# A graph attention layer and a masked transformer layer on eight cores: last unit in halves by the parts of o_t, ScalarE square roots for the last two deviations, five warming products fewer in the head, and the order of work that goes with it

## The chip, the cores and the metric

The kernel runs on the 8 cores of one Trainium2 chip. Each core takes 8 of the 64 batch items; there is no exchange between cores. The metric is the device time of the slowest core in microseconds.

## What is computed

For each of 64 items x of 128 tokens by 256 features (float32), with one adjacency matrix `adj` (128 by 128):

```
h  = max(layernorm(x), 0)
x1 = x + elu(softmax(leaky_relu(s1_i + s2_j) * adj) @ (h W) + beta * h W)      # s1, s2 = (h W) a1, (h W) a2
h1 = max(layernorm(x1), 0)
q, k, v = h1 @ w_qkv            # 8 heads of 32 features
o  = softmax(q k^T / sqrt(32), -inf where adj == 0) @ v
o  = o @ w_proj + b_proj
out = x1 + o + layernorm(o) * gamma + ln_beta
```

## The kernel before

The work unit is one item, u = 0 to 7. Two items form a group g = u // 2, and q, k and v are made for a group at a time. Every engine (TensorE as `pe`, ScalarE as `act`, VectorE as `dve`, GpSimd as `pool`, and the queue of transfers as `sp`) runs a list of calls that is written out by hand, and waits for counts of semaphores. Tables at the top, such as `P_TURNS = turns((0, 0), (0, 1), ...)`, give for each unit the count at which its step is done, so they repeat the order of the calls; tables such as `Z_POOL`, `Z_DVE`, `O_T_ACT`, `O_T_DVE` say which engine does a step, and `..._BANK` tables which of the eight PSUM banks takes a result. An engine never runs a call ahead of one that stands before it.

The steps of one unit, with the names used later:

- head: statistics and moments of x (`layer_stats(0, u)`, `layer_moments`), centring (`centred`), the turn of z by TensorE (`z_turn(0, u)`), `h_copy`, the graph product `gat_product` (L367), `hw_copy` (L734), the turn of the second sum `s2_turn`, `leaky`, `e0_masked`, `negate_max_0`, `p0_exp` (L744), `inverse_0`, `p0_scale`, `p0_turn`, `p0_t_copy`, `att0`, `h_exp`, `elu_low` and `elu_high`, which give x1. Then again statistics, `inverse_std` (the power -1/2 on GpSimd), `norm`, `z_turn(1, u)`, `h_high` and `h_low`: the two parts of h1 from which q, k and v come in three products each (L320, 12 instructions for one of q, k and v of a group).
- middle: `scores(u)` (L447), `maxima(u, s)` on VectorE (L1016, masks and takes the least), `p_exp(u, s)` on ScalarE (L776), `half_inverse`, `p_norm` on GpSimd, the turn `p_turn(u, s)` (L458), `p_t_copy(u, s)` (L784 on ScalarE), the product with v `av(u)` (L475), `o_t_copy(u)`, and `proj(u)`: a bias product (L491) and the products with w_proj (L497). s is one of two halves of the 8 heads, four heads each.
- end: `layer_stats(2, u)` (L931), `layer_moments(2, u)`, `centre`, `residual`, then on GpSimd `add_eps`, `inverse_std` (L1298), `scale_y`, `add_residual` and the store by the queue. Units 6 and 7 differ: p is not scaled before its turn; the inverse sums are spread (`inv_spread`), turned (`inv_turn`, L486) and multiplied in after av (`normalise`, L1055). For unit 7 `result` on VectorE (L1074) takes the place of `scale_y` and `add_residual`, and ScalarE starts its store (L799).

In the kernel before, half s of p holds heads of both parts c of o_t: two of the first 128 rows and two of the last. So `av(u)`, which fills part c = 0 and part c = 1 of one bank, waits for both p_t copies:

```
for s in range(HALF):
    ... wait for the p_t copy of (u, s)
for c in range(C):
    for j in range(HC):
        ... matmul(bk[AV_BANK[u]][j*HD:(j+1)*HD, c*N:(c+1)*N], v of head c*HC+j, p_t[:, j*C+c, :])
```

`keep_warm(bank, n)` (L503) issues n products of 128x512 in bfloat16 on zeros. Their result is never read. The kernel has 17 of them, all in the head.

## Time and profile before

| | us |
|---|---|
| median of the runs | 80.23 (79.8 to 80.48) |
| the profiled execution | 79.97 |
| its span on the slowest core | 78.2 |
| spans of the 8 cores | 77.2 to 78.2 |
| TensorE busy | 71.1 |
| VectorE busy | 62.9 |
| ScalarE busy | 55.9 |
| GpSimd busy | 53.8 |

The profile is of one execution on the slowest core. Between span and time lie 1.8 us outside the program's first and last instruction. Busy times of neighbouring instructions of an engine can overlap a little (one begins while the last one drains), so the distance from start to start is often 0.05 to 0.1 us less than the duration shown.

### The profile page before, as it was taken

To read this page: it belongs to the slowest core of one execution; us is meant where nothing else is said; L and a number is where in the kernel's file an instruction comes from. 1 tells how busy PE (TensorE), PEld (TensorE's weight loads), DVE (VectorE), ACT (ScalarE), POOL (GpSimd) and SP (SyncE) were. 2 spreads that over 40 slices of the span, in tenths; PEclk is the share of its full clock that TensorE was granted. 3 is DMA by queue.
4 is the path that set the end of the run, shared out by engine and by line. 5 is a ranking of instruction groups with operands and counts; after the bars stand their busy time and mean duration, and the time that the engine had idled before them with its cause. 6 is when DMAs were issued, how large, how long until landed. Compare 5 with 4: busy or idle time off the path is not lost.

```text
span 78.2 us, 2070 instructions; the slowest of 8 cores (77.2 to 78.2 us)
## 1 busy us (share of the span) xinstructions
PE 71.1 (91%) x637; PEld 56.7 (73%) x637; DVE 62.9 (81%) x299; ACT 55.9 (71%) x217; POOL 53.8 (69%) x99
## 2 busy tenths in 40 slices
PE   3999999999979999999999999999999999998600
PEld 1355886878656896989989988689888779955400
DVE  3083496659979899999999989999879899986670
ACT  0325239999989987499999997999922999952000
POOL 5253049770799768959967799656999598937850
PEclk9999999999999999999999999999999999999975
DMA  0999933441000000000000000000001101120111
GB/s 0 259 203 230 283 132 126 64 66 26 4 0 0 0 0 0 0 0 13 0 0 0 4 0 0 8 0 0 4 8 67 68 1 67 67 73 6 67 67 67
DMA packets 3525, 3.87 MB, mean 50 GB/s; under 512 B 310, under 2 KB 3258, under 8 KB 3514
## 3 DMA queue, kind: packets, MB, share of 16 engines
q1 hardware_dynamic: 2676, 3.02, 14.4%
q10 hardware_dynamic: 838, 0.72, 3.0%
q8 instruction: 5, 0.08, 0.4%
q14 instruction: 6, 0.05, 0.2%
HBM read 2.69 MB, written 1.05 MB: 48 GB/s over the span
## 4 chain that ended last, share of the span: by engine, by line
PE 72%; ACT 13%; DVE 4%; issue 3%; POOL 3%; POOLq 1%; ACTq 0%
PE bank L320 21%; PE bank L503 8%; ACT p L776 7%; PE bank L458 7%; PE score L447 6%; PE bank L367 6%; PE bank L497 4%; PE bank L397 4%; PE bank L361 4%; PE bank L475 3%; ACT p L744 2%; PE bank L338 1%; ACT p_t L784 1%; PE bank L491 1%; PE bank L386 1%
## 5 line engine op out<-in xcount | busy, mean ns | idle before, releaser
L776 ACT ACTIVATE p<-masked,neg_max 128x128 f32<-128x128 f32 x64 | 24.9, 398 | 1.4 <-DVE neg_max L1016 1.4
L1323 POOL TENSOR_TENSOR p<-p,inv_sum 128x512 f32<-128x512 f32 x12 | 12.6, 1050 | 4.1 <-DVE inv_sum L1030 4.1
L1016 DVE CUSTOM_DVE_ANT_0 masked<-score,mask_add 128x128 f32<-128x128 f32 x64 | 14.3, 287 | 0.2 <-PE score L447 0.2
L776 ACT ACTIVATION_READ_ACCUMULATOR p<-masked,neg_max 128x1 f32 x64 | 12.6, 197 | 0.0
L1298 POOL TENSOR_TENSOR rstd<-var_eps,minus_half 128x1 f32<-128x1 f32 (+1 forms) x18 | 11.0, 608 | 0.9
L1285 POOL TENSOR_TENSOR var_eps<-moments,eps 128x1 f32<-128x1 f32 (+1 forms) x18 | 4.2, 231 | 9.3 <-DVE moments L937 8.9
L320 PE MATMUL bank<-h_hi,wq_lo 128*128 128x256 f32 x32 | 9.6, 301 | 0.1
L320 PE MATMUL bank<-h_lo,wq_hi 128*128 128x256 f32 x32 | 9.0, 281 | 0.0
L320 PE MATMUL bank<-h_hi,wq_hi 128*128 128x256 f32 x32 | 9.0, 281 | 0.0
L458 PE MATMUL bank<-ident,p 128*128 128x128 f32 x60 | 8.4, 274 | 0.0
L497 PE MATMUL bank<-wp,inv_t 128*128 128x256 f32 x32 | 8.2, 379 | 0.0
L503 PE MATMUL bank<-warm 128*128 128x512 bf16 x16 | 6.6, 538 | 1.2 <-DVE warm L1077 1.2
L458 PEld LDWEIGHTS bank<-ident,p 128*128 128x128 f32 x60 | 6.8, 141 | 0.5 <-issue 0.2
L367 PE MATMUL bank<-wx,h 128*128 128x258 f32 x28 | 7.0, 380 | 0.0
L320 PEld LDWEIGHTS bank<-h_hi,wq_lo 128*128 128x128 f32 x32 | 6.0, 189 | 0.7 <-issue 0.5
L320 PEld LDWEIGHTS bank<-h_lo,wq_hi 128*128 128x128 f32 x32 | 6.1, 190 | 0.0
L784 ACT ACTIVATE p_t<-bank 128x512 f32<-128x512 f32 x10 | 5.6, 591 | 0.7 <-PE bank L458 0.6
L320 PEld LDWEIGHTS bank<-h_hi,wq_hi 128*128 128x128 f32 x32 | 6.1, 189 | 0.0
L447 PE MATMUL score<-k,q 32*128 32x128 f32 x128 | 5.8, 296 | 0.0
L497 PEld LDWEIGHTS bank<-wp,inv_t 128*128 128x128 f32 x32 | 5.5, 190 | 0.4
L367 PEld LDWEIGHTS bank<-wx,h 128*128 128x128 f32 x28 | 5.2, 190 | 0.8
L447 PEld LDWEIGHTS score<-k,q 32*128 32x128 f32 x128 | 4.3, 185 | 1.6 <-issue 1.0
(130 smaller groups left out, 192.5 us busy)
## 6 DMA issues: line engine op xcount, KB each, us to landing
out_dram<-exp_h SPq DMA_DIRECT2D x7, 128.0 KB, 1.7
wq<-in_L_gnn_w_qkv_dram SPq DMA_DIRECT2D x1, 768.0 KB, 9.1
xs<-in_x_dram SPq DMA_DIRECT2D x2, 256.0 KB, 6.3
xs<-in_x_dram SPq DMA_DIRECT2D x2, 128.0 KB, 3.5
wx<-in_L_gnn_W_dram ACTq DMA_DIRECT2D x1, 256.0 KB, 4.0
xs<-in_x_dram ACTq DMA_DIRECT2D x1, 256.0 KB, 8.6
wp<-in_L_gnn_w_proj_dram SPq DMA_DIRECT2D x1, 256.0 KB, 2.7
lnb<-in_L_gnn_ln_beta_dram SPq DMA_DIRECT2D x1, 128.0 KB, 3.6
```

The source lines that it names most:

```text
L320: mm = pe.matmul(dst, lhs(i, c), rhs(j, c), start=(n == 0), stop=(n == 3 * C - 1))
L367: mm = pe.matmul(bk[HW_BANK[u]][:, first:last], h[g][:, c, b * N:(b + 1) * N], wx[:, c, first:last], start=(c == 0), stop=(c == C - 1))
L447: mm = pe.matmul(bk[j][:, c * N:(c + 1) * N], q[g][rows, c, tok], k[g][rows, c, tok], start=True, stop=True)
L458: mm = pe.transpose(dst[:, i, :], p[u % NP][:, s * HC + i, :], ident[:, :])
L497: mm = pe.matmul(dst, o_t[u][:, c * N:(c + 1) * N], wp[:, c, :], start=False, stop=(c == C - 1))
L503: pe.matmul(bk[bank][:, :], warm[:, 0:P], warm[:, :], start=True, stop=True)
L776: ins = act.activation(p[u % NP][:, at, :], masked[u % 2][:, at, :], ACT.Exp, scale=-1.0, bias=neg_max[u][:, s, j, c:c + 1], accum_out=sum ...
L784: act.activation(p_t[u % NP][:, s * HC:(s + 1) * HC, :], heads(bk[PT_BANK[u, s]])[:, :, :], ACT.Copy).then_inc(p_t_act, 1)
L1016: ins = dve.tensor_tensor_reduce(masked[u % 2][:, s * HC + j * C + c, :], src[:, j, c, :], mask_add[:, :], 1.0, HIGHEST, ALU.add, ALU.min, ...
L1285: pool.tensor_tensor(var_eps[k][g][:, cols], moments[k][g][:, cols, 1], eps[:, cols], ALU.add).then_inc(eps_added[k], 1)
L1298: pool.tensor_tensor(rstd[k][g][:, cols], var_eps[k][g][:, cols], minus_half[:, cols], ALU.pow).then_inc(rstd_ready[k], 1)
L1323: pool.tensor_tensor(dst, dst, inv.unsqueeze(3).broadcast_to([P, HC // HALF, C, N]), ALU.mult).then_inc(p_normed, 1)
```

## The change

Four things change together.

1. Half s of p now holds the four heads of part s of o_t (heads 4s to 4s+3), in p, p_t, the sums and the maxima. `av(u)` waits for the copy of part c just ahead of the products of part c. For unit 7 `av`, `normalise` and `proj` are cut into halves by c, in banks of their own.
2. The deviations of units 6 and 7 come from ScalarE: `deviation_of(u)` is the square root of variance plus epsilon, and `inverse_deviation(u)` its reciprocal on VectorE. `sqrt_set()` makes a first square root of a constant earlier, with which the table of that function is loaded. `add_eps` and `inverse_std` of units 6 and 7 on GpSimd go.
3. The warming products of the head are 12 and no longer 17.
4. All orders, the engines of some steps and the banks are new. Centring of unit 2 and 7 goes to GpSimd, `norm` of units 1, 6 and 7 to VectorE and of unit 3 to GpSimd; p0_scale 0, 5 and 6 go to GpSimd and 1 to ScalarE; the o_t copies are on VectorE except that of unit 4; ScalarE copies q of groups 0 and 1, k of group 1, v of groups 1 and 2, VectorE the rest (before: ScalarE q of 2, k of 0, 1 and 3); `v_product(0)` stands ahead of `scores(0)` and `v_product(3)` ahead of `scores(6)`.

The core of the diff:

```diff
-            for c in range(C):
-                for j in range(HC):
-                    hh = c * HC + j
-                    ... p_t[u % NP][:, j * C + c, :] ...
+            def av_products(u, c, bank):
+                ... wait for P_T of (u, c)
+                for j in range(HC):
+                    hh = c * HC + j
+                    mm = pe.matmul(bank[j * HD:(j + 1) * HD, c * N:(c + 1) * N], v[g][:, b, hh * HD:(hh + 1) * HD],
+                                   p_t[u % NP][:, hh, :], start=True, stop=True)
...
+            def proj_half(u, c):
+                dst = bk[PROJ_BANK[u]][:, 0:D]
+                if c == 0:
+                    pe.matmul(dst, pick[:, :], bias_parts[:, :], start=True, stop=False)
+                wait_o_t((u, c))
+                mm = pe.matmul(dst, o_t[u][:, c * N:(c + 1) * N], wp[:, c, :], start=False, stop=(c == C - 1))
...
+            def sqrt_set():
+                act.wait_ge(pool_const, 1)
+                act.activation(first_sqrt[:, :], eps[:, 0:1], ACT.Sqrt)
+            def deviation_of(u):
+                act.wait_ge(moments_ready[2], MOMENTS[2][u])
+                act.activation(deviation[g][:, b:b + 1], moments[2][g][:, b, 1:2], ACT.Sqrt, bias=eps[:, 0:1])
...
+            def inverse_deviation(u):
+                dve.wait_ge(deviation_ready, DEVIATIONS[u])
+                dve.reciprocal(rstd[2][g][:, b:b + 1], deviation[g][:, b:b + 1])
...
             p_exp(7, 1)
-            p_t_copy(7, 0)
-            inv_copy(7)
-            p_t_copy(7, 1)
+            p_t_copy(6, 0)
+            p_t_copy(7, 0)
+            sqrt_set()
+            inv_copy(7)
+            p_t_copy(7, 1)
+            deviation_of(6)
+            deviation_of(7)
```

TensorE in the head, from the end of the turn of w to the first graph product, before (`warm` are the warming products, `z0` and `z1` the centred units, `hw1` the product of unit 1):

```order
L503 MATMUL bank6<-warm 128x512 [waits pool_const]
L503 MATMUL bank6<-warm 128x512
L361 MATMUL bank6<-ident,z0 128x128 [waits z_dve0]
L361 MATMUL bank6<-ident,z0 128x128
L329 MATMUL bank5<-ident,a_sb 128x2 [waits pool_const,a_loaded]
L329 MATMUL bank5<-ident,a_sb 128x2
L503 MATMUL bank4<-warm 128x512 x2
L361 MATMUL bank4<-ident,z1 128x128 [waits z_dve0]
L361 MATMUL bank4<-ident,z1 128x128
L346 MATMUL bank5<-a_t,w_t 128x2 [waits w_t_ready,a_t_ready]
L346 MATMUL bank5<-a_t,w_t 128x2 x3
L353 MATMUL bank4<-beta_row,ones_row 128x1 [waits beta_loaded,ones_ready,h_ready]
```

and after:

```order
L360 MATMUL bank6<-ident,z0 128x128 [waits z_dve0,pool_const]
L360 MATMUL bank6<-ident,z0 128x128
L328 MATMUL bank5<-ident,a_sb 128x2 [waits pool_const,a_loaded]
L328 MATMUL bank5<-ident,a_sb 128x2
L528 MATMUL bank4<-warm 128x512
L360 MATMUL bank4<-ident,z1 128x128 [waits z_dve0]
L360 MATMUL bank4<-ident,z1 128x128
L345 MATMUL bank5<-a_t,w_t 128x2 [waits w_t_ready,a_t_ready]
L345 MATMUL bank5<-a_t,w_t 128x2 x3
L352 MATMUL bank4<-beta_row,ones_row 128x1 [waits beta_loaded,ones_ready,h_ready]
L366 MATMUL bank5<-wx,h0 128x258 [waits h_ready,wa_ready]
```

Two warming products ahead of z 0 and two ahead of the first graph product are gone, and one of two ahead of z 1.

TensorE a little later, from the second graph product on, after (`z2` now comes from GpSimd and stands ahead of `hw0`, the s2 turn of unit 0; before, it came from VectorE):

```order
L366 MATMUL bank4<-wx,h0 128x258 [waits h_ready,beta_ready]
L366 MATMUL bank4<-wx,h0 128x258
L385 MATMUL bank5<-ident,hw1 128x128 [waits hw_ready]
L360 MATMUL bank6<-ident,z3 128x128 [waits z_dve0]
L360 MATMUL bank6<-ident,z3 128x128
L360 MATMUL bank7<-ident,z2 128x128 [waits z_pool0]
L360 MATMUL bank7<-ident,z2 128x128
L385 MATMUL bank4<-ident,hw0 128x128 [waits hw_ready]
L360 MATMUL bank5<-ident,z4 128x128 [waits z_dve0,leaky_ready]
L360 MATMUL bank5<-ident,z4 128x128
```

ScalarE from the last exponentials on, before:

```order
L776 ACTIVATE p2,sums6<-masked0,neg_max6 128x128 [waits p_turned,max_ready]
L776 ACTIVATE p2,sums6<-masked0,neg_max6 128x128 x3
L776 ACTIVATE p3,sums7<-masked1,neg_max7 128x128 [waits p_turned,max_ready]
L776 ACTIVATE p3,sums7<-masked1,neg_max7 128x128 x3
L784 ACTIVATE p_t2<-bank4 128x512 [waits av_done,p_turned]
L776 ACTIVATE p3,sums7<-masked1,neg_max7 128x128 [waits p_turned,max_ready]
L776 ACTIVATE p3,sums7<-masked1,neg_max7 128x128 x3
L784 ACTIVATE p_t3<-bank6 128x512 [waits av_done,p_turned]
L792 ACTIVATE inv_t7<-bank6 128x256 [waits inv_turned]
L784 ACTIVATE p_t3<-bank4 128x512 [waits av_done,p_turned]
L799 DMA out_0_dram<-exp_h7 128x256 [waits dve_out_ready]
```

and after:

```order
L793 ACTIVATE p3,sums7<-masked1,neg_max7 128x128 [waits p_turned,max_ready]
L793 ACTIVATE p3,sums7<-masked1,neg_max7 128x128 x3
L793 ACTIVATE p3,sums7<-masked1,neg_max7 128x128 [waits p_turned,max_ready]
L793 ACTIVATE p3,sums7<-masked1,neg_max7 128x128 x3
L801 ACTIVATE p_t2<-bank6 128x512 [waits av_done,p_turned]
L801 ACTIVATE p_t3<-bank2 128x512 [waits av_done,p_turned]
L810 ACT_TABLE_LOAD
L810 ACTIVATE first_sqrt<-eps 128x1 [waits pool_const]
L819 ACTIVATE inv_t7<-bank2 128x256 [waits inv_turned]
L801 ACTIVATE p_t3<-bank3 128x512 [waits av_done,p_turned]
L815 ACTIVATE deviation3<-moments2_3,eps 128x1 [waits moments_ready2] x2
```

The copy of (6, 0) moved behind the last exponentials, and a table load stands between the copies of unit 7.

VectorE at the end, after (`inv_t7` is the normalising of unit 7, `z3` and `exp_h3` residual and centring of unit 3, `rstd2_3` the inverse deviation of a unit of group 3):

```order
L958 BN_STATS stats2_1<-bank7 128x6 [waits proj_done]
L1080 TENSOR_TENSOR inv_t6<-bank4,inv_t6 128x256 [waits inv_t_dve,av_done]
L964 BN_AGGR moments2_1<-stats2_1 128x2 [waits stats_ready2]
L1112 TENSOR_TENSOR z2<-bank5,xs1 128x256 [waits x1b_ready,proj_done]
L1089 TENSOR_TENSOR inv_t7<-bank6,inv_t7 128x128 [waits inv_t_act,av_done]
L1105 SCALAR_TENSOR_TENSOR exp_h3<-bank7,moments2_1,gamma 128x256 [waits moments_ready2]
L958 BN_STATS stats2_3<-bank4 128x6 [waits proj_done]
L1089 TENSOR_TENSOR inv_t7<-bank7,inv_t7 128x128 [waits inv_t_act,av_done]
L964 BN_AGGR moments2_3<-stats2_3 128x2 [waits stats_ready2]
L1112 TENSOR_TENSOR z6<-bank4,xs3 128x256 [waits x1b_ready,proj_done]
L1105 SCALAR_TENSOR_TENSOR exp_h6<-bank4,moments2_3,gamma 128x256 [waits moments_ready2]
L1094 RECIPROCAL rstd2_3<-deviation3 128x1 [waits deviation_ready]
```

Before, unit 3 was finished well ahead of this place; now its residual, statistics and centring stand between the steps of units 6 and 7.

## Rows read from the trace of the kernel before

**Rows 1.** the profile's page: busy us of each engine, share of the span, instructions.
```profile
PE 71.1 (91%) x637; PEld 56.7 (73%) x637; DVE 62.9 (81%) x299; ACT 55.9 (71%) x217; POOL 53.8 (69%) x99
```

**Rows 2.** busy us by stretch: PE, PEld, DVE, ACT, POOL; granted clock; DMA share, GB/s.
```profile
40.00:50.00 10.00, 10.00 (x139) 9.03 (x138) 9.61 (x49) 9.55 (x44) 8.38 (x11) 1.00 0.01 2
...
70.00:74.00 4.00, 3.21 (x28) 1.97 (x26) 2.73 (x9) 0.72 (x2) 3.26 (x7) 1.00 0.11 37
```

**Rows 3.** timeline of TensorE in the head; its second row from the chain of waits.
```profile
1.18 3.60 PE L503 MATMUL bank<-warm 128*128 128x512 bf16 x8 [1.18 <-DVE warm L1077]
...
5.88 0.85 PE bank L503 x2
...
9.19 0.59 PE L503 MATMUL bank<-warm 128*128 128x512 bf16 x2
...
9.62 1.91 PE L367 MATMUL bank<-wx,h 128*128 128x258 f32 x8
...
23.61 0.59 PE L393 MATMUL bank<-ident,p 128*128 128x128 f32 x2 [0.71 <-ACT p L750]
...
25.67 0.36 PE L320 MATMUL bank<-h_hi,wq_lo 128*128 128x256 f32 x1
```

**Rows 4.** the same timeline, ScalarE and GpSimd in the head.
```profile
3.13 1.28 ACT L715 ACT_TABLE_LOAD   x1 [3.13 <-issue]
...
10.69 0.48 ACT L734 ACTIVATE hw<-bank,rstd 128x258 f32<-128x258 f32 x1 [1.65 <-PE bank L367]
...
14.31 0.40 ACT L744 ACTIVATE p<-e,neg_max 128x128 f32<-128x128 f32 x1
...
11.82 1.14 POOL L1303 TENSOR_SCALAR z<-xs,moments 128x256 f32<-128x256 f32 x1 [0.69 <-DVE moments L937]
```

**Rows 5.** chain of waits in order of time, middle: start us, us, engine and line.
```profile
55.74 0.44 PE bank L458 x4
...
56.18 1.42 PE bank L320 x12
...
57.60 0.12 PE bank L491
...
57.72 0.86 PE bank L497 x4
...
58.59 0.66 PE score L447 x16
```

**Rows 6.** timeline of VectorE, first maxima of units 0 and 6; a group of copies.
```profile
L1006 DVE COPY v<-bank 128x512 f32<-128x512 f32 x3 | 2.1, 689 | 0.2 <-PE bank L320 0.2
...
31.36 0.29 DVE L1016 CUSTOM_DVE_ANT_0 masked<-score,mask_add 128x128 f32<-128x128 f32 x1 [0.20 <-PE score L447]
...
59.31 0.29 DVE L1016 CUSTOM_DVE_ANT_0 masked<-score,mask_add 128x128 f32<-128x128 f32 x1
```

**Rows 7.** timeline of ScalarE and chain: copies and exponentials of the last units.
```profile
60.44 1.08 ACT L784 ACTIVATE p_t<-bank 128x512 f32<-128x512 f32 x2 [0.17 <-PE bank L458]
...
61.41 0.40 ACT L776 ACTIVATE p<-masked,neg_max 128x128 f32<-128x128 f32 x1
...
66.89 1.55 ACT p L776 x8
```

**Rows 8.** timeline of all engines in the tail.
```profile
71.45 0.64 PE L475 MATMUL bank<-p_t,v 128*32 128x128 f32 x16
...
72.17 0.42 DVE L1055 TENSOR_TENSOR inv_t<-bank,inv_t 128x256 f32<-128x256 f32 x1
...
72.87 1.03 PE L497 MATMUL bank<-wp,inv_t 128*128 128x256 f32 x4
...
73.93 0.43 DVE L931 BATCH_NORM_STATS2 stats<-bank 128x6 f32<-128x256 f32 x1 [0.62 <-PE bank L497]
...
75.51 0.48 DVE L1074 SCALAR_TENSOR_TENSOR exp_h<-exp_h,rstd,z 128x256 f32<-128x256 f32 x1 [0.22 <-POOL rstd L1298]
...
76.03 0.35 ACTq L799 DMA_DIRECT2D out_dram<-exp_h  x1
```

## What the change should do, before it ran

> **What bounds the kernel now.** I read the page first, then the busy time in stretches, the chain of waits, and last the timeline of each engine in the head, in the middle and in the tail. The page shows TensorE busy in 91% of the span [rows 1]. That figure alone decides nothing, because the stretch from 40 to 50 us shows 10.00 of 10 us on TensorE, 9.61 on VectorE and 9.55 on ScalarE [rows 2]: three engines are full together, so work taken from one of them shows only as far as the other two follow. From 70 us on TensorE is busy in 3.21 of 4 us and ScalarE in 0.72 [rows 2]: here one unit after another runs through a chain of short dependent steps. So there are three stages: a head up to the first q product at 25.67 us [rows 3], a middle up to the exponentials of unit 6 at 61.41 us [rows 7], and a tail.
>
> **The profiled execution.** Its time is 79.97 us, its span 78.2 us. The sums below are made against these. The median of the runs shown is 80.23 us, 0.26 us above that execution, and I add this at the end.
>
> **Part 1: the head.** Before, two warming products stand ahead of the first turn of z and take 0.85 us of the chain, from 5.88 us on; two more stand ahead of the first graph product from 9.19 us and cost 0.43 us (that product starts at 9.62 us) [rows 3]. The eight at the start took 3.60 us, 0.45 us each, those at 9.19 us about 0.22 us each: the lower and the upper level of the clock [rows 3]. After, the two ahead of z 0 and the two ahead of the first graph product are gone, and one of two ahead of z 1. That is 0.85 + 0.43 + about 0.2 = 1.5 us. The inputs of these steps are there in time, since z 0 and z 1 are made from loads that came early, and the copy of w_t by ScalarE is next. It ends about 0.6 us after the turn of w, so not all 0.85 us is got back on that path. I take 1.3 us: the first hw copy would start at 9.4 instead of 10.69 us [rows 4].
>
> Part of it is lost again. Centring z 2 moves from VectorE to GpSimd, where the same operation took 1.14 us (11.82 us) [rows 4], and it stands behind the addition of epsilon and the power for units 2 and 3. TensorE now has turn z 2 ahead of the s2 turn of unit 0, so leaky 0 on ScalarE waits too. I work its place out: moments 2 and 3 at about 9.5 us, the power done at 10.6, z 2 at 11.8, leaky 0 at 12.3, and after two h copies and wq_high the first exponential of the graph softmax near 13.7 us. Before it starts at 14.31 us, with one hw copy more ahead of it (0.48 us long) [rows 4]. The lead is down to about 0.25 us there. From there to the q product ScalarE is short of one scaling of p0 and of one leaky ahead of h_high of units 1 and 0, about 0.35 us each, and VectorE of two centrings, of the two elu parts of unit 3 and of one statistics, against one norm more. I take the lead at the q product as 1.0 us: start at 24.7 us instead of 25.67.
>
> **Part 2: the middle.** The v product of group 0 now stands ahead of scores 0. It is 12 instructions, 1.42 us [rows 5]. So scores 0 comes 1.42 - 1.0 = 0.4 us later than before in spite of the lead; the first maxima on VectorE, which in the kernel before start at 31.36 us [rows 6], are then at 31.3 to 31.8 us; VectorE reaches them by its own queue at about 31.3, and I count from 31.36. From there to scores of unit 6 I count on both engines.
> - TensorE, from the q product to scores 6: one v product more (group 3 moves here from the tail, +1.42), two p turns less (2 x 0.44), one projection less (0.12 + 0.86) [rows 5]: -0.44 us. Scores 6 would start at 58.59 - 1.0 - 0.44 = 57.15 us.
> - VectorE, from the first maxima (31.36) to those of unit 6 (59.31), 27.95 us [rows 6]: one copy of 128x512 of q, k or v less and one p_t copy less (0.69 us long [rows 6], about 0.6 from start to start), one statistics and one residual less, one o_t copy more and two norms more; these are operations on 128x256, 0.43 us long as in [rows 8], and I take 0.40, 0.33, 0.45 and 0.37 us from start to start: -0.6 - 0.6 - 0.4 - 0.33 + 0.45 + 0.75 = -0.7 us. Maxima of unit 6 start at 58.6 us if VectorE keeps its few idle moments, and at 57.9 us if only TensorE bounds.
>
> VectorE is the later of the two, so I take 58.6 us. Four maxima take about 0.85 us and the first exponential of unit 6 starts at 59.55 us instead of 61.41 us [rows 7]. Before, ScalarE was not free then: it waited for av of unit 4, then made three copies ahead of it (two of them 1.08 us [rows 7]). Of the gain of 1.86 us this order gives some back. Between the start of p_exp(6, 1) and the end of p_exp(7, 1) stand four groups of exponentials of 1.55 us each [rows 7] and, before, two copies (o_t 5 and p_t, about 0.75 us); after, three p_t copies of 0.48 us: 6.2 + 1.45 = 7.65 instead of 6.95 us. The last exponential so ends at 67.25 instead of 68.4 us, **1.15 us earlier**. The p_t copies of (2, 0), (5, 1) and (6, 1) are covered only while their turns on TensorE come first; each stalls ScalarE directly if not.
>
> **Part 3: the tail, from the last exponential (E) on.** Before, statistics of unit 7 start at 73.93 us, E + 5.5, the last operation at 75.51 us, E + 7.1, and the store at 76.03 us [rows 8].
> - The halves. av 0.64 us and normalising 0.42 us become second halves of about 0.35 and 0.25 us; the projection (1.03 us, behind its bias product) [rows 8] leaves one half, 0.5 us, behind the last normalised half, unless the two halves stand together at the end: proj_half(7, 0) follows av_half(7, 1) and fills the time of that normalisation. Taken alone -0.3 - 0.2 - 0.5 = -1.0 us.
> - The load of the square root's table. The load at the start took 1.28 us [rows 4]. It stands behind the p_t copy (7, 0) and ahead of inv_copy(7). ScalarE: p_t copies (6, 0) and (7, 0) to E + 0.95, load to E + 2.25, first square root E + 2.4, inv_copy(7) to E + 2.75, p_t copy (7, 1) to E + 3.3. Before av of the last half TensorE has to do proj(6), which ends at about E + 3.6. So the load is hidden, with 0.3 us to spare. The Trainium skill, "ScalarE: Activation LUTs", section "What ACT_TABLE_LOAD costs", states a drain of about 1.38 us on top of the load, 2.66 us in all, for each switch. By that rule p_t copy (7, 1) would end at E + 4.7 us and the cover is gone; our row has the load alone, and its next instruction waited for TensorE anyway, so the trace neither bears out nor excludes it. It is a rival below.
> - VectorE. Behind the last exponential it has, more than before, inv_copy(6), residual, statistics, moments and centring of unit 3, because unit 3 is now late (AV order 1, 0, 4, 2, 5, 3): about 0.45 + 0.35 + 0.4 + 0.1 + 0.45 = 1.75 us, and the second half and a reciprocal, 0.25 us. The last half of normalising so ends at E + 4.5, proj_half(7, 1) at E + 5.25, but moments 6, residual 6, centre 6 and inverse_deviation(6) hold VectorE to E + 5.65. Statistics of unit 7 start there, at 0.15 us later than before: the gain of the halves is used up by VectorE's queue.
> - The deviation. Before, the last operation waited 0.22 us, until GpSimd's power had come [rows 8]; residual and centring of unit 7 lie beside it. Now the square root lies beside the same two, but the reciprocal stands behind them on VectorE, about 0.15 us. From statistics to the last operation 1.55 instead of 1.58 us: nothing.
>
> Sum of the tail: +0.1 us. **Total: -1.15 + 0.1 = -1.05 us**, 78.9 us against 79.97, 79.2 us against the median. TensorE's path alone would give -1.75 us, so I take a little more than the sum, -1.15: **79.1 us**.
>
> **The rivals.**
> 1. *The lead is used up on the way* (79.4 to 80.4 us, middle 79.9). The engines are full together [rows 2]; a new order with a wait of 0.2 us at four or five places on VectorE or ScalarE loses the 1 us. For it: my count of the middle keeps the idle time of before. Chance 0.18.
> 2. *The table switch costs 2.66 us.* Then p_t copy (7, 1) is 1.1 us late behind proj(6), and the rest of the chain with it, but the queue on VectorE hides 0.15: 79.1 + 0.95 = 80.05 us. The page named above says so; chance 0.10.
> 3. *The head's clock falls* (slower). With the products gone TensorE idles from about 10.2 to 11.8 us, waiting for z 2; before, no wait of the head is that long once products run. If the products of 11.8 to 16 us then run at 0.45 us where they ran at 0.22 [rows 3], about 2 us of products take 2 us more: 79.1 + 1.9 = 81.0 us. It decides when that gap alone is enough to bring the lower level. The Trainium skill, "TensorE: Matmul & The Clock Gate", Part 1, has an array that was little busy fall to half rate. Against it: before, TensorE waited 0.71 us ahead of the p0 turns at 23.61 us [rows 3] and went on at the upper level. Chance 0.12.
> 4. *p_norm(3, 1) on GpSimd is late.* It stands behind scale_y(0) now, and p_turn(3, 1) and with it the last exponentials wait for it: 1.0 to 2.5 us, middle 80.9 us. Chance 0.08.
>
> **How the numbers follow.** The forecast's case, 77.9 to 79.6 us, has 0.52. About 1% (0.8 us) is what a measurement of this kernel can tell from no change, so faster means below 79.4 us: 0.50 of the forecast's case and 0.05 of rival 1, together 0.55. Within 1%, 79.4 to 81.0: 0.02 of the forecast's case, 0.13 of rival 1, 0.10 of rival 2, 0.03 of rival 3 and 0.02 of rival 4, together 0.30. Slower: 0.09 of rival 3 and 0.06 of rival 4, 0.15. The range 77.9 to 80.5 us takes in the forecast's case (its lower end the path of TensorE alone with some head gain more) and rivals 1 and 2, about 0.8.
>
> **What would show it.** Part 1: the first hw copy near 9.4 us, z 2 on GpSimd ending near 11.8 us, the first q product near 24.7 us. Part 2: maxima of unit 6 near 58.6 us, the last exponential ending near 67.3 us. Part 3: a gap of about 1.3 us for the table on ScalarE and none on TensorE behind it; statistics of unit 7 directly behind the reciprocal of unit 6 with no idle time of VectorE. It is wrong if the products of 12 to 16 us take 0.2 us more each, if the q product is not earlier, or if ScalarE waits for more than 0.5 us between the exponentials of units 6 and 7.

## The result, and the profile after

| | before | after |
|---|---|---|
| median of the runs, us | 80.08 (79.8 to 80.48) | 79.0 (78.58 to 79.21) |
| profiled execution, us | 79.97 | 79.1 |
| its span, slowest core | 78.2 (core 1) | 77.2 (core 7) |
| spans of the 8 cores | 77.2 to 78.2 | 75.5 to 77.2 |

The ratio is 0.9857, with an interval of 0.9819 to 0.9894: faster, by 1.1 us. The forecast was 79.1 us. Most kernels below have some slow executions, in which one or more cores end over 1% late: the medians in the table of the experiments include them, the ratios and mean spans leave them out (of no_sqrt four of nine executions are left, of z2_beta four of six), and the traces of power_early, before_less_warm and z2_beta are of such an execution, from which the rows shown are of cores that were not late. The page of the kernel after, busy time by engine, answers to [rows 1]:

```profile
PE 70.2 (91%) x632; PEld 56.9 (74%) x632; DVE 62.4 (81%) x304; ACT 57.3 (74%) x218; POOL 53.9 (70%) x96
```

The shares hardly moved, as a rate over all stages would. The list of cores tells more: span and mean granted clock, after.

```profile
core 1: 76.4 us, clock 0.988
...
core 7: 77.2 us, clock 0.973
```

Before, the eight cores ended within 1.0 us. Now one core ends 0.6 us behind the next one, and its clock is the lowest. So core 1, the core of the rows before, is compared with itself, and core 7, which sets the time, separately.

Core 1 after, timelines of TensorE, ScalarE, GpSimd and VectorE, in answer to [rows 3, 4, 6]. (GpSimd's row holds two units: z 2 is its first half and takes until 11.15 us.)

```profile
7.97 2.01 PE L366 MATMUL bank<-wx,h 128*128 128x258 f32 x8
...
9.15 0.48 ACT L754 ACTIVATE hw<-bank,rstd 128x258 f32<-128x258 f32 x1 [1.23 <-PE bank L366]
...
10.00 2.27 POOL L1353 TENSOR_SCALAR z<-xs,moments 128x256 f32<-128x256 f32 x2
...
11.20 0.44 PE L360 MATMUL bank<-ident,z 128*128 128x128 f32 x2 [0.89 <-POOL z L1353]
...
24.41 0.47 PE L319 MATMUL bank<-h_hi,wq_lo 128*128 128x256 f32 x1
...
30.80 0.28 DVE L1042 CUSTOM_DVE_ANT_0 masked<-bank,mask_add 128x128 f32<-128x128 f32 x1
...
57.31 0.29 DVE L1042 CUSTOM_DVE_ANT_0 masked<-bank,mask_add 128x128 f32<-128x128 f32 x1
```

The graph product starts 1.65 us earlier than in [rows 3], the first hw copy 1.5 us, the q product 1.3 us, the maxima of unit 6 two microseconds (59.31 before). On this core the last exponential ends at 66.07 us instead of 68.42.

The tail, core 7 after: first ScalarE and VectorE of the last steps, then TensorE, in answer to [rows 8]:

```profile
67.28 1.25 ACT L801 ACTIVATE p_t<-bank 128x512 f32<-128x512 f32 x2
...
68.55 1.28 ACT L810 ACT_TABLE_LOAD   x1
...
69.84 0.20 ACT L810 ACTIVATE first_sqrt<-eps 128x1 f32<-128x1 f32 x1
...
71.97 1.03 PE L521 MATMUL bank<-wp,inv_t 128*128 128x256 f32 x4
...
72.88 0.15 DVE L1094 RECIPROCAL rstd<-deviation 128x1 f32<-128x1 f32 x1
73.04 0.43 DVE L958 BATCH_NORM_STATS2 stats<-bank 128x6 f32<-128x256 f32 x1
...
73.72 0.29 ACT L815 ACTIVATE deviation<-moments,eps 128x1 f32<-128x1 f32 x1 [1.12 <-DVE moments L964]
...
74.32 0.15 DVE L1094 RECIPROCAL rstd<-deviation 128x1 f32<-128x1 f32 x1
...
74.53 0.48 DVE L1119 SCALAR_TENSOR_TENSOR exp_h<-exp_h,rstd,z 128x256 f32<-128x256 f32 x1
```

The table load stands alone, and the next ScalarE instruction starts 0.01 us behind its end. The statistics of unit 7 follow the reciprocal of unit 6 with no idle time. The two halves of the projection stand directly behind each other (the row of 71.97 us, 1.03 us long) and end at 73.00 us, where that reciprocal ends too (73.03): two paths tie there.

To tell the stages apart I read the same five starts from the timeline of each core and took the mean over the eight. E is the end of the last exponential, "last" the start of the last operation.

| mean over 8 cores, us | q product | q to maxima 6 | maxima 6 to E | E to statistics 7 | E to last | last |
|---|---|---|---|---|---|---|
| before | 25.32 | 33.61 | 9.12 | 5.51 | 7.09 | 75.13 |
| after | 24.46 | 32.89 | 8.76 | 5.72 | 7.21 | 73.32 |
| difference | -0.86 | -0.72 | -0.36 | +0.21 | +0.12 | -1.81 |

From the q product on, the columns are equal on all eight cores of a kernel to within some 0.1 us; only the q product itself scatters. In these two executions the start of the last operation came 1.81 us earlier in the mean, and the slowest core ended 1.0 us earlier.

### The profile page after: what moved, and what is told of

Its sections match the earlier page's. It is cut to its first block, busy times and chain, and to the rows that moved or that the text cites. A ratio compares the mean times of both kernels' runs of the same rounds, so it can differ in the third digit from the quotient of the medians.

```text
span 77.2 us, 2058 instructions; the slowest of 8 cores (75.5 to 77.2 us)
## 1 busy us (share of the span) xinstructions
PE 70.2 (91%) x632; PEld 56.9 (74%) x632; DVE 62.4 (81%) x304; ACT 57.3 (74%) x218; POOL 53.9 (70%) x96
## 3 DMA queue, kind: packets, MB, share of 16 engines
HBM read 2.69 MB, written 1.05 MB: 48 GB/s over the span
## 4 chain that ended last, share of the span: by engine, by line
PE 77%; ACT 7%; DMA 6%; DVE 5%; issue 1%; SPq 0%; DVEq 0%
PE bank L319 22%; PE bank L457 10%; PE bank L512 8%; PE bank L366 8%; PE bank L446 7%; DMA xs<-in_x_dram 6%; PE bank L476 6%; PE bank L360 4%; PE bank L396 4%; ACT p L764 2%; PE bank L509 1%; PE bank L385 1%; DVE stats L958 1%; PE bank L392 1%; ACT exp_h L774 1%; PE bank L345 1%
## 5 line engine op out<-in xcount | busy, mean ns | idle before, releaser
L1042 DVE CUSTOM_DVE_ANT_0 masked<-bank,mask_add 128x128 f32<-128x128 f32 x64 | 14.5, 284 | 0.9 <-ACT p L793 0.7
L1348 POOL TENSOR_TENSOR rstd<-var_eps,minus_half 128x1 f32<-128x1 f32 (+1 forms) x16 | 10.0, 624 | 0.9
L457 PE MATMUL bank<-ident,p 128*128 128x128 f32 x64 | 9.4, 279 | 0.0
L366 PE MATMUL bank<-wx,h 128*128 128x258 f32 x32 | 9.4, 438 | 0.0
L366 PEld LDWEIGHTS bank<-wx,h 128*128 128x128 f32 x32 | 6.8, 222 | 1.2
L512 PE MATMUL bank<-wp,inv_t 128*128 128x256 f32 x28 | 7.1, 379 | 0.0
L360 PE MATMUL bank<-ident,z 128*128 128x128 f32 x32 | 6.1, 281 | 1.1 <-DVE z L970 1.1
L528 PE MATMUL bank<-warm 128*128 128x512 bf16 x12 | 5.1, 548 | 1.2 <-DVE warm L1122 1.2
L754 ACT ACTIVATE hw<-bank,rstd 128x258 f32<-128x258 f32 x8 | 3.7, 474 | 3.2 <-PE bank L366 3.2
L958 DVE BATCH_NORM_STATS2 stats<-xs 128x6 f32<-128x256 f32 x8 | 3.2, 418 | 3.4 <-DMA xs<-in_x_dram 3.4
```

The costliest lines, as they stand in the source:

```text
L360: mm = pe.transpose(bk[Z_BANK[k][u]][:, c * N:(c + 1) * N], z[u][:, c * P:(c + 1) * P], ident[:, :])
L366: mm = pe.matmul(bk[HW_BANK[u]][:, first:last], h[g][:, c, b * N:(b + 1) * N], wx[:, c, first:last], start=(c == 0), stop=(c == C - 1))
L457: mm = pe.transpose(dst[:, i, :], p[u % NP][:, s * HC + i, :], ident[:, :])
L512: mm = pe.matmul(dst, o_t[u][:, c * N:(c + 1) * N], wp[:, c, :], start=False, stop=(c == C - 1))
L528: pe.matmul(bk[bank][:, :], warm[:, 0:P], warm[:, :], start=True, stop=True)
L1042: ins = dve.tensor_tensor_reduce(masked[u % 2][:, hh, :], bk[j][:, s * N:(s + 1) * N], mask_add[:, :], 1.0, HIGHEST, ALU.add, ALU.min, neg ...
```

## The experiments

Ratios are against the kernel before, run beside each; the intervals are of 95%. Stages as in the table above. "Spans" are the mean over all cores and the mean of the slowest core, over the executions compared. The kernel before ran beside three groups of kernels, so its row has ranges.

| kernel | ratio | median us | E to statistics | E to last | spans: mean, slowest |
|---|---|---|---|---|---|
| before | 1 | 80.1 to 80.2 | 5.51 | 7.09 | 77.70 to 77.82, 78.20 to 78.34 |
| after, again | 0.9856 [0.982, 0.9892] | 79.01 | 5.72 | 7.21 | 76.35, 77.06 |
| orders_alone | 1.0048 [1.0019, 1.0078] | 80.43 | 6.27 | 8.81 | 78.04, 78.67 |
| no_sqrt | 1.0026 [0.9967, 1.0086] | 80.99 | 5.72 | 8.97 | 77.88, 78.42 |
| power_early | 0.9973 [0.9938, 1.0008] | 80.26 | 5.72 | 7.49 | 77.43, 78.04 |
| before_sqrt | 0.9955 [0.9929, 0.9981] | 79.85 | 5.51 | 7.00 | 77.58, 77.98 |
| no_halves | 0.9901 [0.9868, 0.9935] | 79.28 | 6.27 | 7.77 | 76.73, 77.42 |
| warm_back | 0.9856 [0.9825, 0.9886] | 78.9 | 5.71 | 7.21 | 76.48, 77.03 |
| before_less_warm | 1.0006 [0.9969, 1.0044] | 80.4 | 5.51 | 7.08 | 77.72, 78.48 |
| z2_dve | 0.9843 [0.9793, 0.9893] | 78.81 | 5.72 | 7.21 | 76.28, 76.96 |
| z2_beta | 0.9787 [0.9743, 0.983] | 78.63 | 5.71 | 7.21 | 76.20, 76.58 |
| z2_beta_warm | 0.9821 [0.9785, 0.9857] | 78.72 | 5.72 | 7.21 | 76.40, 76.85 |
| z2_beta_wq | 0.9821 [0.9782, 0.986] | 78.77 | 5.72 | 7.21 | 76.19, 76.86 |

### The new order without its helpers

orders_alone is the kernel after with three parts undone: the five products are back, units 6 and 7 get their power from GpSimd, unit 7 is not cut into halves. no_sqrt undoes the square roots alone; its new lines on GpSimd:

```diff
+            add_eps(2, 6)
+            inverse_std(2, 6)
             scale_y(6)
             add_residual(6)
+            add_eps(2, 7)
+            inverse_std(2, 7)
```

> The changed kernel without its three named parts: five warming products back, deviations from GpSimd, unit 7 whole. What is left is the new order, engines and banks, and the heads of p by parts of o_t. From the runs before (products 0, square roots 1.4 us, halves 0.4 us): GpSimd's queue still holds the last power back, so 80.1 to 80.6 us, a ratio of 1.00 to 1.007; the exponentials end as early as in the changed kernel (about 1.5 us ahead of the kernel before). If the parts add up independently, 80.9 us.

> The changed kernel with the deviations of units 6 and 7 from GpSimd (addition of epsilon and power) as before, so without the table load. My theory: the table load (1.28 us in the trace) is hidden behind the projection of unit 6 and the reciprocals cost VectorE 0.15 us twice; the time is that of the changed kernel within 0.2 us. The rival, that the square roots bring the gain, expects 0.5 us or more over the changed kernel.

In orders_alone the last exponential ends 1.46 us earlier than before (66.58 against 68.04 us in the mean), and all of it is gone at the last operation: E + 8.81 instead of E + 7.09. no_sqrt shows where. Its core 0, GpSimd and VectorE at the end:

```profile
73.52 0.61 POOL L1385 TENSOR_TENSOR exp_h<-exp_h,rstd 128x256 f32<-128x256 f32 x1
...
74.21 0.72 POOL L1390 TENSOR_TENSOR exp_h<-exp_h,z 128x256 f32<-128x256 f32 x1
74.89 0.19 POOL L1330 TENSOR_TENSOR var_eps<-moments,eps 128x1 f32<-128x1 f32 x1
75.16 0.55 POOL L1343 TENSOR_TENSOR rstd<-var_eps,minus_half 128x1 f32<-128x1 f32 x1
75.75 0.49 DVE L1116 SCALAR_TENSOR_TENSOR exp_h<-exp_h,rstd,z 128x256 f32<-128x256 f32 x1 [1.90 <-POOL rstd L1343]
```

The moments of unit 7 were there at about 73.1 us, but its epsilon and power stood on GpSimd behind scaling and adding of unit 6, which in turn stood behind those of unit 3, now late. VectorE waited 1.90 us, where it had waited 0.22 us [rows 8]. My expectation of a small loss was wrong: 1.76 us of the chain, 1.4 us of the slowest span. The interval of no_sqrt is wide (0.9967 to 1.0086), but the 1.76 us is there on all eight cores of its trace. The square roots are what makes the new order pay.

power_early is no_sqrt with epsilon and power of unit 7 moved ahead of the scaling of unit 6:

> The changed kernel with the deviations of units 6 and 7 from GpSimd, but the two operations of unit 7 ahead of the scaling and adding of unit 6. Tells GpSimd's queue from the price of the power itself. If the queue was the 1.9 us that the last operation waited, the last power now ends near E + 8.0 us, the result of unit 7 is 1.2 us earlier than in the run without the square roots, but unit 6 is stored after it: 79.2 to 79.8 us. If the power itself costs the time, 80.5 us or more.

The last operation comes at E + 7.49, waiting 0.41 us for the power, but scaling and adding of unit 6 now end after it. Core 2:

```profile
73.39 0.61 POOL L1385 TENSOR_TENSOR exp_h<-exp_h,rstd 128x256 f32<-128x256 f32 x1
73.46 0.83 DVE L1116 SCALAR_TENSOR_TENSOR exp_h<-exp_h,rstd,z 128x256 f32<-128x256 f32 x1 [0.41 <-POOL rstd L1343]
...
74.08 0.78 POOL L1390 TENSOR_TENSOR exp_h<-exp_h,z 128x256 f32<-128x256 f32 x1
```

The sum ends at 74.86 us, 0.6 us behind VectorE's result (74.29), and unit 6 is then stored last. Against no_sqrt this reordering brings back about 0.4 us of time (0.9973 against 1.0026), where the square roots bring 1.4 us, and less than I had expected (79.2 to 79.8 us). In this order it is not a substitute for taking the work off GpSimd.

before_sqrt is the reverse, the square roots put on the kernel before (same `sqrt_set()` behind the copy (7, 0), reciprocals on VectorE):

> The kernel before with the square roots alone: table load and first square root behind the p_t copy (7, 0), deviations of units 6 and 7 from ScalarE, reciprocals on VectorE. In the kernel before, GpSimd's queue is nearly free at the end: its last power holds the last operation back by 0.22 us. So the gain is 0 to 0.2 us; by the table load (1.28 us against 0.84 us that ScalarE waited there) p_t copy (7, 1) moves back by 0.7 us, behind which projection 6 ends at about the same time. 79.9 to 80.4 us. If the square roots are worth 1.4 us by themselves, 78.7 us.

It gained 0.36 us (0.0045 of 80.2), a little more than the 0 to 0.2 us expected. Only 0.09 us of it lies between E and the last operation, the stage in which the edit stands; where the rest comes from is not shown. ScalarE, core 1:

```profile
68.66 1.28 ACT L798 ACT_TABLE_LOAD   x1
69.95 0.20 ACT L798 ACTIVATE first_sqrt<-eps 128x1 f32<-128x1 f32 x1
```

Again 1.28 us and nothing behind it. The same edit is worth 0.36 us in the old order and 1.4 us (0.9856 against 1.0026) in the new one; by the chain from E on, 0.09 us and 1.76 us.

### Halves

no_halves puts `av(7)`, `normalise(7)` and `proj(7)` back as whole steps:

```diff
-            av_half(7, 1)
-            proj_half(7, 0)
-            proj_half(7, 1)
+            av(7)
+            proj(7)
```

> The changed kernel with unit 7 whole again: av, normalising and projection of unit 7 in one piece, the projection behind both parts of o_t. My theory: the queue of VectorE, not the chain through TensorE, sets the start of the last statistics (E + 5.7 us, E being the end of the last exponential); whole, the chain takes over: av 0.64, normalising 0.42, projection 1.2 us from about E + 4.1 us, so statistics at E + 6.3 to 6.5, the time 0.4 to 0.8 us over the changed kernel. The rival, that the halves are hidden and bring nothing, expects less than 0.2 us.

Core 0, TensorE and VectorE:

```profile
69.75 0.65 PE L476 MATMUL bank<-p_t,v 128*32 128x128 f32 x16
...
70.94 1.13 PE L512 MATMUL bank<-wp,inv_t 128*128 128x256 f32 x4 [0.23 <-DVE inv_t L1079]
...
72.11 0.43 DVE L957 BATCH_NORM_STATS2 stats<-bank 128x6 f32<-128x256 f32 x1 [0.36 <-PE bank L512]
```

Without the halves VectorE waits 0.36 us for the projection ahead of the statistics; these come at E + 6.27 instead of E + 5.72. The halves are worth 0.55 us of the chain and about 0.36 us of the time (0.0045 between the ratios, whose intervals overlap; I had expected 0.4 to 0.8 us): less than the 1.0 us of the steps alone. The projection itself ends at E + 6.24 us here and at E + 5.68 us in the kernel after, on all eight cores, because there its two halves run together behind the last part of av. VectorE's queue, free at E + 5.71 us, would not have let the statistics start earlier either.

### The five warming products

warm_back returns them to the kernel after, before_less_warm takes them from the kernel before:

```diff
+            keep_warm(6, 2)
             z_turn(0, 0)
             a_turn()
-            keep_warm(4, 1)
+            keep_warm(4, 2)
...
             pe.wait_ge(wa_ready, 1)
+            keep_warm(5, 2)
             gat_product(1)
```

> The changed kernel with the five warming products at their old places (two ahead of the turn of z 0, one more ahead of z 1, two ahead of the first graph product). Theory A, the products only fill: the first hw copy comes about 1.2 us later on undisturbed cores, the q product 0.5 to 1 us later, the time is 79.3 to 79.8 us. Theory B, the products keep the clock up on the cores that decide: no core shows a granted clock under 0.9 between 8 and 12 us, the slowest core is then one of equal cores, and the time is 78.3 to 79.0 us, no longer than that of the changed kernel or shorter.

> The kernel before with the same five warming products left out and nothing else. If they are only fill: the first hw copy 1 us earlier, the q product 0 to 0.5 us earlier (ScalarE and VectorE are full from 12 us on), 79.6 to 80.1 us. If a core falls to the lower level of the clock in the head, that core sets the time and it is 80.3 to 81.0 us.

Neither moved the time. The traces show what the products cost, and what may be lost without them. First the busy time in stretches. Core 7 after, from 6 us on, and below it core 1 after (PE, PEld, DVE, ACT, POOL, granted clock, DMA share, GB/s):

```profile
6.00:8.00 2.00, 0.94 (x10) 0.92 (x9) 1.52 (x5) 0.63 (x3) 0.74 (x2) 1.00 0.95 238
8.00:10.00 2.00, 2.00 (x8) 1.78 (x9) 1.07 (x5) 0.17 (x1) 0.15 (x1) 0.55 0.85 304
10.00:12.00 2.00, 2.00 (x7) 1.52 (x7) 1.93 (x8) 0.48 (x1) 1.92 (x4) 0.60 0.21 82
```

```profile
6.00:8.00 2.00, 2.00 (x17) 1.85 (x16) 0.70 (x3) 1.16 (x5) 0.53 (x1) 1.00 0.94 260
8.00:10.00 2.00, 2.00 (x11) 1.72 (x11) 1.88 (x7) 0.48 (x1) 0.88 (x3) 1.00 0.90 275
10.00:12.00 2.00, 1.11 (x9) 0.87 (x8) 0.64 (x4) 1.23 (x4) 2.00 (x3) 1.00 0.27 99
```

On core 7 the granted clock is 0.55 and 0.60 over four microseconds, a mean between the levels of 2.4 and 1.2 GHz. Ahead of that TensorE was busy 0.94 of 2 us. The timeline of core 7 shows why it stood idle: the input of unit 1 landed late, and there is no filler.

```profile
5.97 0.43 DVE L958 BATCH_NORM_STATS2 stats<-xs 128x6 f32<-128x256 f32 x1 [1.56 <-DMA xs<-in_x_dram]
...
7.09 0.44 PE L360 MATMUL bank<-ident,z 128*128 128x128 f32 x2 [1.06 <-DVE z L970]
...
8.76 3.39 PE L366 MATMUL bank<-wx,h 128*128 128x258 f32 x8
...
10.88 0.48 ACT L754 ACTIVATE hw<-bank,rstd 128x258 f32<-128x258 f32 x1 [2.36 <-PE bank L366]
```

The graph product takes 3.39 us, against 1.91 us in [rows 3]. The q product of this core starts at 25.64 us, where the mean of the others is 24.3: the fall and the late input together cost this core 1.3 us. Core 0 of the same execution fell too (granted 0.65 and 0.50 from 8 to 12 us), after a stretch with TensorE busy in 1.73 of 2 us. With the five products back, no core of the profiled execution is below full clock between 8 and 12 us. All traces taken together say the same: in the five kernels with all 17 products (before, before_sqrt, orders_alone, warm_back, z2_beta_warm) none of the 40 cores is below full clock from 8 to 12 us; in the nine traces with 12 products 8 of 72 cores fell there, one or two cores in six of the traces and none in three. One of the six is before_less_warm, so the fall does not need the new order. The mean clocks over the whole span fit: the lowest of a core is 0.972 to 0.978 in all nine executions compared of the kernel after and 0.981 to 0.984 in all six of warm_back, although these means also hold the end of the span, where the granted clock falls on most cores (0.84 to 1.00 from 68 to 76 us on the cores of the kernel after).

The fall is not all that makes a core the last one. In the nine executions of the kernel after, twelve of the 72 cores have a mean clock below 0.98, as in its traces only the cores that fell in the head have, and their spans are 0.7 us longer in the mean (76.9 against 76.2 us). But the core that ends last is one of them in only five of the nine; in the other four its clock is 0.983 to 1.0. In the profiled execution of after_again it is core 1, with 77.2 us. Its busy time in the same stretch, and below it VectorE and TensorE:

```profile
8.00:10.00 2.00, 0.48 (x3) 0.17 (x2) 0.96 (x4) 0.48 (x1) 0.00 (x0) 1.00 0.92 278
```

```profile
9.16 0.43 DVE L958 BATCH_NORM_STATS2 stats<-xs 128x6 f32<-128x256 f32 x1 [1.04 <-DMA xs<-in_x_dram]
...
9.83 1.14 PE L366 MATMUL bank<-wx,h 128*128 128x258 f32 x4 [1.52 <-DVE beta_ident L935]
```

TensorE was busy in 0.48 of 2 us there and stayed at full clock. What it waited for is `beta_identity()`, which stood on VectorE behind the statistics of unit 3, whose input landed late.

So the spans give two sides of a trade: without the products the mean core ends 0.1 to 0.2 us earlier (76.3 against 76.48 us), while the slowest ends at 77.07 and 77.03 us. The eight-core time is that of the slowest, so the products show no worth either way.

With the products, what makes the slowest core slow? Core 2 of warm_back, the chain of waits:

```profile
1.63 7.53 DMA xs<-in_x_dram
10.77 0.70 POOL rstd L1350
11.47 1.14 POOL z L1355
12.66 0.44 PE bank L360 x2
```

The transfer with units 2 and 3 lands at 9.16 us on this core, and behind it lie power and centring of z 2 on GpSimd, as the prediction had them in their order.

### The way of z 2

z2_dve gives centring of unit 2 back to VectorE. z2_beta also puts `beta_identity()`, for which the graph product of unit 0 waits, ahead of the statistics of unit 3. z2_beta_warm adds the five products, z2_beta_wq delays the load of w_qkv until the inputs of units 2 and 3 are there. The edits of z2_beta:

```diff
-Z_POOL = [turns(2, 5, 6, 7),
+Z_POOL = [turns(5, 6, 7),
...
-            layer_stats(0, 3)
             beta_identity()
+            layer_stats(0, 3)
             layer_stats(0, 2)
...
             centred(3)
+            centred(2)
```

> The changed kernel with the centring of unit 2 on VectorE, as in the kernel before. In the chain of the changed kernel GpSimd's power for units 2 and 3 (0.70 us) and its centring (1.14 us) lie between the moments and the turn of z 2. On VectorE the centring takes 0.35 us and waits for no power: the turn of z 2 comes about 1.5 us earlier, the q product 0.4 to 1.0 us earlier, the time is 78.0 to 78.6 us. If ScalarE is full from 12 us on anyway and only queues, 78.8 us or more.

> The changed kernel with the centring of unit 2 on VectorE and the beta identity ahead of the statistics of unit 3, which wait for a transfer. In the run with the centring alone the graph product of unit 0 waited 1.00 us for the beta identity. That wait should go; if it mattered, the q product comes 0.2 to 0.5 us earlier and the time is 78.3 to 78.7 us. If the landing of the inputs of units 2 and 3 sets the head of the slowest core, nothing changes there: 78.7 to 78.9 us.

> The kernel beside it with the five warming products back. If the lower clock on one core in some executions sets the slowest core, this is 0.2 to 0.5 us faster than without them; if the products only delay the first units, it is 0 to 0.4 us slower. By the first runs both effects cancel: the same within 0.2 us, no core under 0.9 of the granted clock at 8 to 12 us.

> As the one with the centring and the beta identity moved, and the load of w_qkv (768 KB, landing 9.1 us after its issue) issued only when the inputs of units 2 and 3 have landed. If the landing of these inputs (8.4 to 9.4 us) sets the head, they land 1 to 2 us earlier, the turn of z 2 and the q product come 0.5 to 1 us earlier and the time is 77.8 to 78.3 us. Against it: w_qkv lands later, 12.5 to 13.5 us, and ScalarE waits for it at its first split near 13 us; if that decides, 78.8 us or more.

z2_dve alone is within its interval of the kernel after, and not at the 78.0 to 78.6 us expected. Its core 7, TensorE, shows a wait left over:

```profile
10.11 1.14 PE L366 MATMUL bank<-wx,h 128*128 128x258 f32 x4 [1.00 <-DVE beta_ident L935]
```

`beta_identity()` needs only a product that was done at about 8 us, but stood behind statistics of unit 3, which waited for their input. With it moved, z2_beta is the fastest kernel of the study: 0.9787, faster than before by 1.7 us and than the kernel after by 0.5 us, although the intervals of the two still touch (0.983 against 0.982), and z2_beta_warm and z2_beta_wq, which hold the same edits, are at 0.9821. A gain over the kernel after is likely but not shown. Core 1 of z2_beta:

```profile
9.47 0.66 DVE L970 TENSOR_SCALAR z<-xs,moments 128x256 f32<-128x256 f32 x2
...
10.08 0.60 PE L360 MATMUL bank<-ident,z 128*128 128x128 f32 x4
```

z 2 and z 3 are turned together at 10.08 us, where z 2 alone came at 11.20 us. The five products on top (0.9821) keep the clock up on all cores, but bring no time. Delaying w_qkv brings none either: the statistics of unit 3 start at 8.3 us in the mean of the cores, against 8.7 us in z2_beta_warm, and then on four cores ScalarE waits for w_qkv itself. Its core 7:

```profile
13.19 0.63 ACT L719 ACTIVATE wq_hi<-wq 128x512 fp32r<-128x512 f32 x1 [1.10 <-DMA wq<-in_L_gnn_w_qkv_dram]
```

## Why the prediction was right, and where it was not

The forecast of 79.1 us met 79.0 (a change of -1.15 us was forecast, -1.1 us measured), but its sum did not hold in every term. The middle gained more than I had counted, and the slowest core kept less of it than the mean core. That the two cancel is luck: no step of the prediction had either.

**Part 1, the head.** In outline it held. First hw copy 9.15 us on core 1 (said: 9.4), z 2 from GpSimd turned at 11.20 us, on core 4 at 11.87 (said: done at 11.8), the q product 0.86 us earlier in the mean (said: 1.0). Yet the 1.3 us that I gave to the products at the first hw copy was too much: in the mean that copy comes 0.96 us earlier (10.31 to 9.35 us), and with the products back (warm_back) it is at 9.98 us, so they account for 0.63 us of it. At the q product they account for 0.15 to 0.4 us (24.87 us with them, 24.46 and 24.72 in the two traces without). The step that failed is counting what the products give back as time: with and without them the ratio is 0.9856. In the profiled execution of after_again, as in that of warm_back, the core that ends last is one that waits for the inputs of units 2 and 3, so that products ahead of them cost it nothing. I had taken all cores to be as the profiled one.

**Part 2, the middle.** Mis-sized. "VectorE is the later of the two", maxima of unit 6 at 58.6 us: they came at 57.31 us on core 1, and the last exponential at 66.07 instead of the 67.25 forecast. The step that failed is that one engine is the later. The maxima wait for all scores of the unit; these start at 56.52 us and are done at 57.25, and VectorE, which never stood idle just ahead, starts the maxima at 57.31: the two paths tie, as they do before (59.25 and 59.31 us). On both paths I had counted too small a gain.

TensorE: the q product is at 24.41 us on this core instead of 24.7, and from there to the scores of unit 6 I had -0.44 us by the list of products, where it measured -0.74 (32.85 to 32.11 us). Where these 0.3 us lie is open. They are not between the q, k and v products: the first two groups of 24 take 2.83 and 2.80 us from first to last start before, 2.89 and 2.80 us after.

VectorE: its first maxima, put at 31.36 us, came at 30.80. From there to the maxima of unit 6 I had counted -0.7 us, and it measured 27.95 to 26.51, -1.44 us. By the starts on core 1, about half of the missing 0.74 us is in the list: the operations without `bias_low` came to -1.07 us, most of the difference in the q, k and v copies (-0.84 instead of -0.6) and in the second o_t copy (+0.19 instead of +0.45). The other half is in waits, which I had kept as they were: without the one behind `bias_low` they fell from 0.80 to 0.43 us. `bias_low` itself took 0.69 us less and gave nothing, as VectorE then waited 0.71 us (last section).

Which part of the new order brings which part of the middle was not tried; orders_alone shows only that the order as a whole does it (q to maxima 32.89 us, as in the kernel after). From maxima 6 to E I had 8.65 us, measured 8.76: right.

**Part 3, the tail.** Statistics at E + 5.72 (said: E + 5.65), last operation at E + 7.21 (said: E + 7.2), table load hidden, statistics directly behind VectorE's queue: right in place and size. Three readings of mine were still wrong or too simple. The projection was to end at E + 5.25 us and ended at E + 5.68: TensorE ties with VectorE there, and is not ahead of it. "The deviation ... nothing" holds for this pair of kernels only: I compared the square root with the power at its old place, not with where the new order would put it. Measured in the new order it is 1.76 us of the chain, so a term put at nothing is the largest of the tail. And of the halves I said that their 1.0 us was used up; 0.55 us of it is real, without which the tail would be at E + 7.77.

**Rivals.** Rival 1 (the lead is used up on the way) did not happen: the stage behind the q product gained more, not less. Rival 2 (2.66 us for the switch) is refuted: 1.28 us and the next instruction 0.01 us later, in two kernels. The Trainium skill, "ScalarE: Activation LUTs", section "What ACT_TABLE_LOAD costs", has the same 1.28 us for the load; the drain on top of it is not in these traces, at least where the instruction that stands before the load has ended. Rival 3 (the head's clock falls) did happen, in a form that I had not given it: not on all cores and not in the gap ahead of z 2 (TensorE waited 0.89 us there on core 1 and 1.32 us on core 4, at full clock), but on one or two of the eight cores in the traces of the kernel after, two microseconds earlier. I had priced it at 1.9 us with a chance of 0.12 as a case by itself; judging by the mean clock, the cores that it meets end 0.7 us behind the others in the mean, and in five of the nine executions one of them ends last. Rival 4 (GpSimd late with `p_norm(3, 1)`) did not show: maxima 6 to E is shorter than before.

**The sum as measured.** Over the nine executions of the kernel after, the mean core's span fell by 1.4 us (77.70 to 76.3) and the slowest by 1.1 us (78.20 to 77.1): the rest is the distance from the mean core to the slowest, which was 0.5 us and is 0.8 us. By parts, from the runs: new order alone +0.4 us of time, square roots in it -1.4, halves -0.36, five products 0. These do not simply add up (they give some -1.3 us, measured -1.15): the last three were each taken from the full kernel, and with GpSimd's power as the last to come the halves are hidden (E + 8.81 without them, E + 8.97 with them).

## What to carry to other kernels

When an order makes a step late, follow it through every queue behind it, to the last operation: here the gain of 1.46 us at the last exponential reached the end only because two tiny powers had been taken off GpSimd's queue, and the same edit was worth a quarter of that in the old order. A span of several cores is set by its worst core, so filler that costs each core a little can be free, and its removal can bring nothing; look at the spread of the cores before counting a saving on the profiled one. A shorter instruction is not yet a gain: look at where the next one starts. Here `bias_low` took 0.69 us less, and the instruction behind it still started 1.13 us after it, as before.

## What the runs showed that I had not expected

One VectorE instruction took 1.10 us or 0.41 us by what GpSimd did. `bias_low` is a TENSOR_TENSOR of 1x256 with both operands in SBUF. Core 1 before, GpSimd and VectorE, and below it core 1 after:

```profile
49.03 1.05 POOL L1323 TENSOR_TENSOR p<-p,inv_sum 128x512 f32<-128x512 f32 x1
49.26 1.10 DVE L917 TENSOR_TENSOR bias_parts<-bias_rows,bias_parts 1x256 fp32r<-1x256 f32 x1
...
50.39 0.29 DVE L1016 CUSTOM_DVE_ANT_0 masked<-score,mask_add 128x128 f32<-128x128 f32 x1
```

```profile
42.39 0.41 DVE L944 TENSOR_TENSOR bias_parts<-bias_rows,bias_parts 1x256 fp32r<-1x256 f32 x1
42.44 1.27 POOL L1372 TENSOR_TENSOR p<-p,inv_sum 128x512 f32<-128x512 f32 x1 [0.44 <-DVE z L976]
...
43.52 0.29 DVE L1042 CUSTOM_DVE_ANT_0 masked<-bank,mask_add 128x128 f32<-128x128 f32 x1 [0.71 <-ACT p L793]
```

Before, it begins while GpSimd's multiplication runs (to 50.08 us) and ends 0.28 us behind it. After, it begins 0.05 us ahead of the same multiplication, takes 0.41 us, and GpSimd's takes 1.27 us instead of 1.05. It is so on all eight cores of both kernels (1.05 to 1.11 us, and 0.41 us). The Trainium skill, "SBUF — State Buffer", section "SBUF: two separate sides", says that a VectorE operation with two inputs in SBUF and a GpSimd operation that reads SBUF take a shared port pair in turns, the later one blocked until the first has ended; these rows agree in both directions, though the later one needs about 0.13 us less behind the first one's end than it takes alone (0.28 us instead of 0.41 before, 0.91 us instead of 1.05 after). No run here moved this instruction alone. It brought no time: after, VectorE waited 0.71 us behind it for an exponential of ScalarE, and the next maxima start 1.13 us behind its start in both kernels.

The other is that the cores of one kernel part ways in the head, and that the clock does. A head with TensorE busy in 0.94 of 2 us, its longest wait 1.06 us, was followed by a granted clock of 0.55 (core 7 after); one with 1.73 of 2 us by 0.65 (core 0 after); and core 1 of after_again, busy in 0.48 of 2 us with a wait of 1.52 us, kept 1.00. So neither the busy time just ahead nor the longest wait tells these cores apart. Nor does the landing of unit 1: it was late on core 7 after (its statistics start at 5.97 us), but on core 5 of after_again, which fell to 0.50, they start at 4.36 us. What decides which core is met stays open; what the runs show is that with the five products none of 40 cores was.
